# Mixing stage: who splits the halves, who writes the lists, and how the expert choice is grouped

## The diff under test

ScalarE writes the high half straight from PSUM, VectorE subtracts for the low half, and GpSimd keeps only the four divisions and the list writes, which are no longer tied to tiles: after each division it writes lists up to a fixed count (4, 7, 14, 22 tiles). The wo product gets three PSUM buffers instead of two. The groups of the expert choice become 7, 7, 7, 6 and 5 tiles; the last one inside the stage takes its six parts in four passes, and the stage has one pass less. Comparison tiles of the choice become bf16. Before, 17 tiles' lists are written in the stage and 15 after it; with the change it is 22 and 10.

```diff
--- before.py
+++ after.py
@@ -690,7 +690,7 @@
             per_body(dve, BODIES, body)
 
 
-GROUPS = ((0, 8), (8, 8), (16, 8), (24, 4), (28, 4))
+GROUPS = ((0, 7), (7, 7), (14, 7), (21, 6), (27, 5))
 SPARE = 2
 LATE = (6, 7)
 
@@ -724,7 +724,7 @@
     for n in ("picked", "sum0", "sum1"):
         rt[n] = sb(n, [P, 4 + G, E])
     rt["mine"] = sb("mine", [P, 2, G, E])
-    rt["gt"], rt["eq"] = sb("gt", [P, G, E, E]), sb("eq", [P, G, E, E])
+    rt["gt"], rt["eq"], rt["first"] = sb("gt", [P, G, E, E], BF16), sb("eq", [P, G, E, E], BF16), sb("first", [P, E, E], BF16)
     rt["slot_f"], rt["lane"], rt["half"] = sb("slot_f", [P, 2, G]), sb("lane", [P, 2, G], I32), sb("half", [P, 2, G], I32)
     rt["bias"], rt["earlier"], rt["below"] = sb("bias", [P, E]), sb("earlier", [P, E, E]), sb("below", [P, P])
     rt["starts"], rt["ones"], rt["region"], rt["carry"] = sb("starts", [P, NTILE]), sb("ones", [P, P]), sb("region", [P, E]), sb("carry", [P, E])
@@ -735,7 +735,7 @@
     rt["owns"], rt["owner"], rt["from_base"], rt["col"] = (sb("owns", [P, NTILE, E]), sb("owner", [P, NTILE]),
                                                            sb("from_base", [P, NTILE]), sb("col", [P, NTILE]))
     for n in ("loaded", "constants", "step", "abs_ready", "exp_ready", "one_ready", "ln_ready", "soft_ready",
-              "score_ready", "picked_summed", "place_ready", "place_read", "carried", "counted", "counts_read", "placed", "listed"):
+              "score_ready", "picked_summed", "place_ready", "place_read", "carried", "counted", "counts_read", "placed", "listed", "tokens_set"):
         rt[f"{n}_sem"] = sem(f"route_{n}")
     rt["steps"] = 0
     return rt
@@ -779,6 +779,14 @@
                      start=True, stop=False)
     nc.tensor.matmul(ps[:, 0:n * E], rt["ones"][:, :], rt["excl"][:, 0:n, :].rearrange("p t e -> p (t e)"),
                      start=False, stop=True).then_inc(rt["place_ready_sem"], 1)
+
+
+def route_tokens(nc, pool, rt, NT):
+
+    pool.wait_ge(rt["loaded_sem"], 5 * 16)
+    nc.gpsimd.tensor_copy(rt["entry"][:, :, :, 0], rt["token"][:, :].unsqueeze(1).broadcast_to([P, TOPK, NT]))\
+        .then_inc(rt["tokens_set_sem"], 1)
+    pool.wait_ge(rt["tokens_set_sem"], 1)
 
 
 def route_lists(nc, pool, rt, d, g, tiles):
@@ -829,12 +837,13 @@
             if g == 0:
                 dve.wait_ge(rt["loaded_sem"], 5 * 16)
                 dve.wait_ge(rt["constants_sem"], NCONST)
+                after(nc.vector.tensor_copy(rt["first"][:, :, :], rt["earlier"][:, :, :]))
             after(nc.vector.tensor_tensor(v["biased"], v["score"], rt["bias"][:, :].unsqueeze(1).broadcast_to([P, n, E]), ALU.add))
             other = v["biased"].unsqueeze(2).broadcast_to([P, n, E, E])
             mine = v["biased"].unsqueeze(3).broadcast_to([P, n, E, E])
             nc.vector.tensor_tensor(gt, other, mine, ALU.is_gt)
             after(nc.vector.tensor_tensor(eq, other, mine, ALU.is_equal))
-            after(nc.vector.tensor_tensor(eq, eq, rt["earlier"][:, :, :].unsqueeze(1).broadcast_to([P, n, E, E]), ALU.mult))
+            after(nc.vector.tensor_tensor(eq, eq, rt["first"][:, :, :].unsqueeze(1).broadcast_to([P, n, E, E]), ALU.mult))
             after(nc.vector.tensor_tensor(gt, gt, eq, ALU.add))
             after(nc.vector.reduce_sum(v["rank"], gt, AX.X))
         if part == 4:
@@ -863,7 +872,6 @@
                 after(nc.vector.scalar_tensor_tensor(out=rt["mine"][:, 1, 0:n, :], in0=v["rank"], scalar=1.0, in1=of,
                                                      op0=ALU.is_equal, op1=ALU.mult))
                 after(nc.vector.reduce_sum(to, rt["mine"][:, :, 0:n, :], AX.X))
-            nc.vector.tensor_copy(entry[:, :, :, 0], rt["token"][:, t0:t0 + n].unsqueeze(1).broadcast_to([P, TOPK, n]))
             half, lane = rt["half"][:, :, 0:n], rt["lane"][:, :, 0:n]
             after(nc.vector.tensor_copy(half, rt["slot_f"][:, :, 0:n]))
             after(nc.vector.tensor_scalar(lane, half, P - 1, None, ALU.bitwise_and))
@@ -915,6 +923,9 @@
 
     RAW_FROM = NT // SUB - T // CH
     LEFT = len(GROUPS) - 1
+    NW = 3
+
+    LISTED_AFTER = (4, 7, 14, 22)
     identf, logits, rt, halves = keep["identf"], keep["logits"], keep["route"], keep["halves"]
     with ExitStack() as ctx:
         def sb(name, shape, dt):
@@ -935,7 +946,7 @@
         rstd = [sb(f"rstd{i}", [P, 1], F32) for i in range(2)]
         shift = [sb(f"shift{i}", [P, 1], F32) for i in range(2)]
         eps = sb("eps", [P, 1], F32)
-        ps_w = [ctx.enter_context(nc.psum_tensor(f"ps_w{i}", [P, C], F32)) for i in range(2)]
+        ps_w = [ctx.enter_context(nc.psum_tensor(f"ps_w{i}", [P, C], F32)) for i in range(NW)]
         ps_x = [ctx.enter_context(nc.psum_tensor(f"ps_x1{i}", [P, C], F32)) for i in range(2)]
         ps_l = [ctx.enter_context(nc.psum_tensor(f"ps_l{i}", [P, 512], F32)) for i in range(2)]
         ps_r = ctx.enter_context(nc.psum_tensor("ps_r", [P, 512], F32))
@@ -965,9 +976,10 @@
 
             due = {}
             for g, (t0, n) in enumerate(GROUPS[:LEFT]):
-                for part in range(6):
-                    due.setdefault(min(t0 + n + ROUTE + part, NT + ROUTE), []).append((g, part))
-            for u in range(NT + ROUTE + 1):
+
+                for part, after in enumerate((0, 1, 1, 2, 3, 3) if g == LEFT - 1 else range(6)):
+                    due.setdefault(t0 + n - 1 + ROUTE + after, []).append((g, part))
+            for u in range(NT + ROUTE):
                 yield (u if u < NT else None, u - BACK if 0 <= u - BACK < NT else None,
                        u - ROUTE if 0 <= u - ROUTE < NT else None, due.get(u, []))
 
@@ -1017,16 +1029,17 @@
                         pe.wait_ge(attn_loaded[i], (front // SUB // 2 + 1) * 16)
                         if front // SUB >= RAW_FROM:
                             pe.wait_ge(last_divided, front // SUB - RAW_FROM + 1)
-                    if front >= 2:
-                        pe.wait_ge(summed, front - 1)
+                    if front >= NW:
+                        pe.wait_ge(summed, front - NW + 1)
                     for k in range(KC):
-                        last = nc.tensor.matmul(ps_w[front % 2][:, :], attnT[i][:, k, s * P:(s + 1) * P], wo[:, k, :],
+                        last = nc.tensor.matmul(ps_w[front % NW][:, :], attnT[i][:, k, s * P:(s + 1) * P], wo[:, k, :],
                                                 start=(k == 0), stop=(k == KC - 1))
                     last.then_inc(mixed, 1)
                 if back is not None:
                     pe.wait_ge(x1_ready, back + 1)
                     if back >= 2:
                         pe.wait_ge(x1_copied, back - 1)
+                        pe.wait_ge(high_ready, back - 1)
                     for k in range(KC):
                         last = nc.tensor.transpose(ps_x[back % 2][:, k * P:(k + 1) * P],
                                                    x1[back % R][:, k * P:(k + 1) * P], identf[:, :])
@@ -1059,6 +1072,14 @@
                     act.wait_ge(var_ready, u + 1)
                     nc.scalar.activation(std[u % 2][:, :], meanvar[u % 2][:, 1:2], ACT.Sqrt,
                                          bias=eps[:, :]).then_inc(std_ready, 1)
+                if back is not None:
+                    i, s = back // SUB % 2, back % SUB
+                    if s == 0 and back >= 2 * SUB:
+                        act.wait_ge(halves_stored[i], back // SUB // 2 * 16)
+                    nc.scalar.copy(halves[i][:, 0, :, s * P:(s + 1) * P],
+                                   ps_x[back % 2][:, :].rearrange("p (k t) -> p k t", t=P)).then_inc(high_ready, 1)
+                if front is not None:
+                    u = front
                     act.wait_ge(shift_ready, u + 1)
                     if u >= R:
                         act.wait_ge(x1_turned, u - R + 1)
@@ -1088,29 +1109,30 @@
                     dve.wait_ge(mixed, u + 1)
                     if u >= 2:
                         dve.wait_ge(x1_ready, u - 1)
-                    nc.vector.tensor_tensor(res[u % 2][:, :], ps_w[u % 2][:, :], x[u % R][:, :], ALU.add)\
+                    nc.vector.tensor_tensor(res[u % 2][:, :], ps_w[u % NW][:, :], x[u % R][:, :], ALU.add)\
                         .then_inc(summed, 1)
                     dve.wait_ge(summed, u + 1)
                     nc.vector.bn_stats(stats[:, :], res[u % 2][:, :]).then_inc(norm_step, 1)
                     dve.wait_ge(norm_step, 2 * u + 1)
                     dve.nop(nofuse=True)
                     nc.vector.bn_aggr(meanvar[u % 2][:, :], stats[:, :]).then_inc(var_ready, 1)
+                if scored is not None:
+                    dve.wait_ge(logits_ready, scored + 1)
+                    nc.vector.tensor_copy(logits[:, scored, :], ps_l[scored % 2][:, 0:E]).then_inc(logits_copied, 1)
                 if back is not None:
                     i, s = back // SUB % 2, back % SUB
-                    dve.wait_ge(x1_copied, back + 1)
                     if s == 0 and back >= 2 * SUB:
```

(33 more changed lines are left out.)

## What the kernel has to compute

```python
x = _layernorm(x + attn(x, wq, wk, wv, wo))          # attn: rope, softmax, out @ wo
scores = jnp.sqrt(jax.nn.softplus(x @ gate_w.T))     # 4096 x 8
_, idx = jax.lax.top_k(scores + gate_b, 2)
weights = jnp.take_along_axis(scores, idx, axis=1)
for e in range(8):
    y = y + _expert(x, w1[e], w2[e], w3[e], cw[:, e])   # silu(x w1.T) * (x w3.T) * cw, then w2.T
x = _layernorm(x + y + _expert(x, sw1, sw2, sw3))
```

## Where the time went without the edit

| what | us |
|---|---|
| time, median of 3 | 3741.18 |
| profiled execution, its own time | 3764.81 |
| profiled execution, span | 3763.3 |
| mixing: first wo matmul starts | 2994.5 |
| mixing: last wo matmul starts | 3172.5 |
| mixing: last VectorE instruction starts | 3195.86 |
| next stage: first TensorE matmul starts | 3196.35 |
| next stage: its last TensorE matmul starts | 3232.44 |
| per tile on VectorE: sum, statistics, high half (mean) | 0.691, 0.695, 0.402 |
| per tile on VectorE: shift (mean) | 0.855 |
| per tile on ScalarE: turned x1 out of PSUM, x1 (mean) | 0.582, 0.813 |
| per tile on GpSimd: low half (mean) | 1.151 |
| one list write on GpSimd (mean in mixing) | 0.980 |

### One profiled run, no edit

The page is one execution under the profiler, slowest core; times in us unless marked ns, Lnnn a source line. Parts: engine busy times, 40 slices in busy tenths (PEclk is TensorE's granted clock), DMA queues, the critical chain, the costliest instruction groups (busy, mean ns, idle before and its releaser), DMA issues. The chain is left out here.

```text
span 3763.3 us, 87902 instructions
## 1 busy us (share of the span) xinstructions
PE 3524.9 (94%) x29416; PEld 1598.5 (42%) x29417; DVE 3098.8 (82%) x3375; ACT 2580.6 (69%) x4849; POOL 587.1 (16%) x685
## 2 busy tenths in 40 slices
PE   8949998999999999999999999999999897699988
PEld 5613332333333333333333333333333354488854
DVE  4558997999999989999999999999999767344446
ACT  2207886888888878888888888888888634244332
POOL 3310014001001000100000010001001035466630
PEclk9958998999999989999999999999999998899999
DMA  4520015102001010101111010111102253466666
GB/s 133 151 63 20 19 37 204 23 14 57 23 17 51 20 24 18 55 14 26 38 33 23 20 55 14 23 35 41 23 15 61 64 203 107 124 119 116 117 144 186
DMA packets 120762, 238.28 MB, mean 63 GB/s; under 512 B 29696, under 2 KB 33216, under 8 KB 117152
## 3 DMA queue, kind: packets, MB, share of 16 engines
q1 hardware_dynamic: 72640, 118.46, 11.7%
q0 software_dynamic: 37936, 90.98, 10.5%
q10 hardware_dynamic: 9744, 23.07, 1.7%
HBM read 137.68 MB, written 93.65 MB: 61 GB/s over the span
## 5 line engine op out<-in xcount | busy, mean ns | idle before, releaser
L649 DVE TENSOR_REDUCE blockmax<-ps_m 128x2 f32<-128x1024 f32 x2088 | 2547.6, 1225 | 174.9 <-PE ps_m L534 151.1
L634 ACT ACTIVATE probs<-ps_s 128x512 f32<-128x512 f32 x4096 | 2223.7, 596 | 498.6 <-PE ps_s L566 440.5
L534 PE MATMUL ps_m<-kT,qT 48*128 48x512 f32 x4176 | 1545.2, 463 | 52.0 <-DMA qT<-scratch_q_parts 33.6
L566 PE MATMUL ps_s<-qT,kT 50*128 50x512 f32 x4096 | 1549.4, 454 | 43.1 <-ACT probs L634 22.8
L580 PE MATMUL ps_o<-probs,vs 128*32 128x256 f32 x16384 | 1316.3, 396 | 13.9 <-issue 13.9
L566 PEld LDWEIGHTS ps_s<-qT,kT 50*128 50x128 f32 x4096 | 633.7, 188 | 903.6 <-ACT probs L634 841.8
L534 PEld LDWEIGHTS ps_m<-kT,qT 48*128 48x128 f32 x4176 | 621.4, 190 | 93.0 <-DVE blockmax L649 56.8
L580 PEld LDWEIGHTS ps_o<-probs,vs 128*32 128x32 f32 x16384 | 331.8, 108 | 766.9 <-issue 397.4
L428 POOL COPY vs<-v_all 128x256 f32 (+1 forms) x64 | 25.5, 399 | 2258.4 <-PE ps_o L580 2230.1
L1568 DVE TENSOR_TENSOR moe_hid<-ps_mu,moe_gated 128x256 f32<-128x256 f32 (+1 forms) x120 | 50.4, 420 | 142.9 <-PE ps_mu L1458 142.9
L1023 PE MATMUL ps_w<-wo,attnT 128*128 128x512 f32 x256 | 128.0, 648 | 32.3 <-issue 18.4
(11 more groups left out here) (199 smaller groups left out, 2309.8 us busy)
## 6 DMA issues: line engine op xcount, KB each, us to landing
qT<-scratch_q_parts SPq DMA_DIRECT2D x396, 64.0 KB, 2.1
scratch_q_parts<-stage SPq DMA_DIRECT2D x32, 512.0 KB, 6.2
kT<-scratch_k_parts SPq DMA_DIRECT2D x102, 128.0 KB, 4.4
scratch_total<-zero POOLq DMA_DIRECT2D x34, 256.0 KB, 6.8
xt<-in_xT SPq DMA_DIRECT2D x8, 1024.0 KB, 5.2
scratch_attnT<-result SPq DMA_DIRECT2D x256, 32.0 KB
attnT<-scratch_attnT SPq DMA_DIRECT2D x8, 1024.0 KB, 6.5
x<-in_x SPq DMA_DIRECT2D x32, 256.0 KB, 2.7
```

The lines of the kernel that those rows point to most:

```text
L534: last = nc.tensor.matmul(ps[:, side, :], qT[r][rows, u * P:(u + 1) * P], kT[kr][rows, kb * CH:(kb + 1) * CH], start=True, stop=True)
L566: nc.tensor.matmul(ps_s[q % RING][:, :], kT[r // NCH % 2][rows, s * P:(s + 1) * P], qT[r % NQ][rows, x // 2 * CH:(x // 2 + 1) * CH], start ...
L634: nc.scalar.activation(probs[s % NR][:, j * CH:(j + 1) * CH], ps_s[q % RING][:, :], ACT.Exp).then_inc(probs_ready, 1)
L649: nc.vector.reduce_max(blockmax[rr % 2][:, :, u, kb], ps[:, :, :], AX.X).then_inc(max_scores_read, 1)
```

## Forecast, written ahead of the run

The prediction took TensorE to bound the mixing stage's undisturbed stretches. Savings of 27 + 8 + 12.6, about 48 us, less a few for new waits, led to 3696 us, between 3684 and 3714.

## On the chip

New time over old: 0.9929, so faster.

The changed kernel takes 3726.86 us (median of 15 runs, 3718.05 to 3745.42) against 3754.05 us for the kernel before in 15 runs (3741.15 to 3776.18). The ratio is 0.9929, 95% interval 0.991 to 0.9948, so the gain is 27 us. Two things missed: the gain was forecast at 45 us, and the base it was taken from, the median of three early runs (3741.18 us), was 12.9 us under the median of fifteen.

What follows compares the result with a forecast made beforehand.

Steps and rivals of the forecast that it cites:

- TensorE bounds the stage, and the four waits for the division and the slow clock behind them go: Mixing stage: TensorE sets 4.77 us a tile; wo-product waits for GpSimd's division, 18.4 us, and the slow clock should go.
- 27 us from first to last wo matmul: Mixing stage: 20.8 us over twelve tiles and some 6 for the first wait, about 27 us saved.
- The third buffer covers the bursts: Mixing stage: VectorE and ScalarE stay near 3 us a tile; the third PSUM buffer covers the expert choice's bursts.
- About 8 us from a shorter end: Mixing stage's end, 23 us from the last wo matmul, loses a pass and is packed tighter: about 8 us.
- 12.6 us from ten list writes fewer: Behind the mixing stage: at 1.26 us each, the chain ends 12.6 us sooner, still later than TensorE.
- 3696 us: Whole kernel's forecast time, between 3684 and 3714; chance of faster by over 0.5% 0.93.

## Review

### Why the prediction was right in direction and too large

The main cause of the measured gain is GpSimd's program order. In the kernel before, each of the last four chunks of the wo product waited for a division that GpSimd could not reach, as it stood behind a subtraction that waited for VectorE: 18.4 us of waits, with a slow tile behind each. Moving the division ahead of that subtraction, alone, in the kernel before, left 4.8 us of these waits and took the stretch from first to last wo matmul from 178.0 to 161.4 us; the whole change reached 165.6. The time of the whole kernel came to 0.9968 of before by it (0.9939 to 0.9997), against 0.9929 with the whole change. The second cause is the ten list writes taken out of the next stage: with them put back there, the first routed expert came 62.6 us behind that stage's start instead of 48.9, and the whole stretch up to it was 11.0 us longer. The stretch from the first wo matmul to the first routed expert lost 28.7 us with the change; the moved division alone took 17.1 from it, the list writes 11.0, and these two together are 28.1. The first was measured in the kernel before and the second in the changed one, so their sum is a check and not a proof. Splitting the halves between ScalarE and VectorE was one way to free GpSimd's program; the third PSUM buffer gave about 2 us.

Point by point:

- *TensorE bounds the stage, and the four waits for the division and the slow clock behind them go.* Right in the first half: no wait for the division is left, and GpSimd itself waits 69.1 us for the loads of two of them. Three slow tiles stayed, behind other waits.
- *So 27 us from first to last wo matmul.* This is the step that failed; it was 12.4 us. The forecast took the undisturbed pace of 4.77 us a tile for the whole stretch, and held that the third buffer covers VectorE's bursts for the expert choice. It does not, because the burst reaches TensorE another way: the place product, TensorE's small matmul that gives each token its place in the lists, stands in TensorE's own program and needs VectorE's running sums. It waited 3.60, 2.39 and 2.39 us, with 5.2 us of slow tiles behind, 13.6 us in all, about the 14.6 that are missing. In the kernel before, two of the place products stood right behind tiles that had waited 5.76 and 5.77 us for a division, so no row of waits named them inside the stretch; with the division moved alone, place-product waits of 2.06 and 0.85 us came out there. The third stood behind the last wo product, with a wait of 4.45 us that the trace of before did show, and the new groups of 7 tiles brought it into the stretch.
- *The third buffer covers the bursts.* Wrong as a mechanism: with two buffers in the changed kernel the stretch took 167.2 us instead of 165.6, so the third one gives 1.6 us, and with it the three waits are still there.
- *About 8 us from a shorter end.* It was 1.6. The packed parts of the last group make TensorE wait 5.24 us for the sums at 3180.95, and two list writes behind them hold the stage open: it ends 3.95 us behind the last of them. With no list writes at that place it was 2.9 us shorter.
- *12.6 us from ten list writes fewer.* Right: the stretch behind the stage lost 14.7 us, and the writes are worth 13.7 by the run that put them back (11.0 net of the stage's end). The chain of writes, list read and gather still ended behind TensorE's own work, as forecast.
- *3696 us.* Beside the gain, the base was off: 3741.18 us was the median of three runs, and fifteen gave 3754.05. From that base the forecast gain would have led to 3709 us, and the time was 3726.86.

One experiment shows how much of the missing part can be had. In the changed kernel with the last part of each expert choice one pass later, the three waits went, but the stretch fell only to 159.2 us. TensorE then waited for ScalarE's copies in passes with table loads of 1.28 us. The changed kernel has the same loads without such waits; the difference is that ScalarE had waited 2.68 us for VectorE's statistics ahead of them. So TensorE is not the only limit of the stage: VectorE's bursts stand right behind, by way of its running sums or by way of ScalarE. The Trainium skill, in "ScalarE: Activation LUTs", section "What ACT_TABLE_LOAD costs", has 1283 ns for such a load, and the trace agrees with its 1.28 us. The whole kernel was no faster (3735.82 us, ratio to before 0.9931 against 0.9929).

### What to carry to other kernels

When a wait is taken away, look through the engine's own program for the next instruction that needs another engine, and ask whether it was ready before or only hidden by the wait: here two instructions that had been ready in time stood right behind waits of 5.76 and 5.77 us, and waited themselves (2.06 and 0.85 us) once those waits were gone or down to 1.24 us. When groups are cut anew, look also at what moves in among the work that sets the pace: the third wait came in that way. Before splitting work anew, try whether the late step can simply stand earlier in its engine's program: two swapped steps gave more of the stage's gain (16.6 us) than the whole change did (12.4), though not the gain of the list writes. And a time forecast as a number needs a base from enough runs: three runs here were 13 us off, half of the effect.

### What was not expected of the hardware

VectorE's shift, one element per partition, took 0.855 us on average before and 0.159 to 0.161 in its 32 instances after the change. In the mixing stage of the kernel before it ran beside GpSimd's subtraction:

```profile
3073.19 1.15 POOL L1134 TENSOR_TENSOR halves<-x1T,halves 128x512 f16<-128x512 f32 x1 [5.85 <-DVE halves L1103]
3073.36 1.00 DVE L1109 SCALAR_TENSOR_TENSOR shift<-meanvar,rstd 128x1 f32<-128x1 f32 x1
```

It ends at 3074.36, as the subtraction does (3074.34). In the changed kernel the division at 3069.78 did the same to a product of the choice: 1.34 us (3069.95 to 3071.29, the division ends at 3071.04), where the same instruction on as many columns took 0.39 at 3109.96, with no GpSimd instruction beside it. The Trainium skill says in "SBUF — State Buffer", section "Who interferes with whom", that a VectorE instruction with two SBUF inputs contends with a GpSimd instruction that reads SBUF; both pairs agree. It cost VectorE some 22 us in the stage, and still it was not what bounded the time: with the contention left in place and only the division moved, the stretch was 4.2 us shorter than in the changed kernel.

The end of the stage was held by list writes. In the changed kernel and in the one with the later choice, the next stage began 3.95 and 3.96 us after the last write inside the stage had ended on GpSimd. With no writes there, TensorE waited 2.3 us for the next stage instead of 5.15. What GpSimd does in these four microseconds no row names, and no run took it apart.
